# Neighbour-list keys as a minimum of two terms made by ScalarE and TensorE

## The edit

The key becomes the minimum of two terms. ScalarE writes the word times 2 to the power 20 into the key buffer (`key_scale`). TensorE, right after the word matmuls, puts the base into a second range of 256 columns of the same bank by a matmul over one row of ones, and adds the words to it by the same eight matmuls once more. VectorE then does one operation (minimum) in place of two. `key_scale` of a tile waits for its words and for the key buffer, and stands at these places in ScalarE's order:

- tile 0: after the exp of step 4 of the first additive layer; tile 1: after step 7
- tile 2 and tile 3: the same in the second additive layer
- tiles 4, 5, 6: after the last exp of the head groups 0, 1, 2 (half 15)
- tile 7: after half 9 of head group 3
- graphs 0 and 1: right after `adj_T`

```diff
+        wbaseb = sb("wbaseb", [1, NW], BF16)
...
-            V.tensor_copy(wbase[:, :], wbase[:, :].bitcast(I32))
+            V.tensor_copy(wbaseb[:, :], wbase[0:1, :].bitcast(I32))
...
             def make_key(g, t, bank):
 
                 to = key[:, t // 2 % 2, t % 2, :]
-                dve.wait_ge(words_full.sem, words_full.of(g, t + 1))
-                V.scalar_tensor_tensor(out=to, in0=ps[:, bank, 0:NW], scalar=0.0, in1=wbase[:, :], op0=ALU.is_gt,
-                                       op1=ALU.mult).then_inc(key_based.sem, 1)
-                dve.wait_ge(key_based.sem, key_based.of(g, t + 1))
-                V.tensor_tensor(to, to, ps[:, bank, 0:NW], ALU.add).then_inc(key_made.sem, 1)
+                dve.wait_ge(key_scaled.sem, key_scaled.of(g, t + 1))
+                V.tensor_tensor(to, to, ps[:, bank, NW:2 * NW], ALU.min).then_inc(key_made.sem, 1)
...
+            def key_scale(g, t, bank):
+
+                act.wait_ge(words_full.sem, words_full.of(g, t + 1))
+                if t >= 4:
+                    act.wait_ge(list_steps.sem, list_steps.of(g, 2 * ((t // 2 - 2) * TK + TOPS)))
+                elif not_first(g):
+                    act.wait_ge(list_steps.sem, list_steps.before(g, 2 * ((t // 2 + 2) * TK + TOPS)))
+                A.activation(key[:, t // 2 % 2, t % 2, :], ps[:, bank, 0:NW], ACT.Copy,
+                             scale=2.0 ** 20).then_inc(key_scaled.sem, 1)
...
                     if half == 12:
                         ahead(adj_T, t, ABANK)
+                    if half == 15:
+                        ahead(key_scale, t, ABANK)
...
                 for jt in range(T):
-                    last = M(ps[:, bank, jt * JW:(jt + 1) * JW], adjT[:, jt * P:(jt + 1) * P], wgt[:, :],
-                             start=True, stop=True)
+                    M(ps[:, bank, jt * JW:(jt + 1) * JW], adjT[:, jt * P:(jt + 1) * P], wgt[:, :], start=True, stop=True)
+                M(ps[:, bank, NW:2 * NW], onesb[0:1, :], wbaseb[:, :], start=True, stop=False)
+                for jt in range(T):
+                    last = M(ps[:, bank, NW + jt * JW:NW + (jt + 1) * JW], adjT[:, jt * P:(jt + 1) * P], wgt[:, :],
+                             start=False, stop=(jt == T - 1))
                 last.then_inc(words_full.sem, 1)
```

More of the change, by code:

```diff
@@ L234, in build @@
         words_full = count("words_full", T)
-        key_based = count("key_based", T)
+        key_scaled = count("key_scaled", T)
         key_made = count("key_made", T)
@@ L1144, in bits_first @@
                         ahead(adj_bits, 1)
+                    elif jt == 4:
+                        ahead(key_scale, 0, ABANK)
                     elif jt == 7:
                         ahead(adj_T, 1, ABANK)
+                        ahead(key_scale, 1, ABANK)
                 def bits_second(jt):
@@ L1153, in bits_second @@
                     elif jt == 4:
+                        ahead(key_scale, 2, ABANK)
                         ahead(adj_bits, 3)
@@ L1156, in bits_second @@
                         ahead(adj_T, 3, ABANK)
+                        ahead(key_scale, 3, ABANK)
                     else:
@@ L1213, in masks @@
                         ahead(adj_T, 7, ABANK)
+                    if half == 9:
+                        ahead(key_scale, 7, ABANK)
                     if half == 14:
@@ L1233, in tile @@
                     adj_T(g, t, MXB + t % 2)
+                    key_scale(g, t, MXB + t % 2)
                 load_mask(a, 0)
```

## The computation

```python
mask = A != 0
pri = -jnp.arange(N, dtype=jnp.float32)
scores = jnp.where(mask, pri, neg_inf)
vals, idx = jax.lax.top_k(scores, 25)
feats = jax.vmap(lambda x, i: x[i])(X, idx)
agg = feats.max(axis=2)          # of the valid ones; 0 joins where degree <= 25
```

## Where the time went without the edit

| what | value |
|---|---|
| time, median of 3 runs | 2851.29 us (2845.53 to 2852.54) |
| the profiled execution: its time, its span | 2850.19 us, 2848.3 us |
| TensorE matmul busy | 2102.0 us (74%) |
| VectorE busy | 1983.9 us (70%) |
| ScalarE busy | 1236.1 us (43%) |
| GpSimd busy | 1579.7 us (55%) |
| chain of waits that ended last, by engine | TensorE 56%, VectorE 14%, issue 11%, ScalarE 9%, GpSimd 7% |
| mean granted TensorE clock | 0.863 of full speed |
| VectorE, base times (word > 0), L548, x64 | median 424 ns |
| VectorE, plus word, L551, x64 | median 421 ns |
| TensorE, word matmuls L1277, x512 | 23.7 us busy, 181 ns mean of one |
| VectorE idle before L548, waiting for L1277 | 88.0 us in 40 waits |

### Its profile

How to read it: one execution, slowest core, us unless ns; L and a number is a source line. 1 busy time by engine, 2 the same in 40 slices (tenths; PEclk the granted TensorE clock), 3 DMA queues, 4 the chain that set the end, 5 groups by cost and what they waited for, 6 DMA issues and landing times.

```text
span 2848.3 us, 41080 instructions
## 1 busy us (share of the span) xinstructions
PE 2102.0 (74%) x12074; PEld 1038.6 (36%) x12074; DVE 1983.9 (70%) x6081; ACT 1236.1 (43%) x1521; POOL 1579.7 (55%) x1608
## 2 busy tenths in 40 slices
PE   2111576987789876987689876987689876987698
PEld 1100353335423453335423452335423552334323
DVE  8433567876788777876788777877788667735563
ACT  3200332674336632673336532573337522572254
POOL 4777777746677366736676366737676367200000
PEclk9999976997779976998779876998779986997799
DMA  5556447724574345624574345534583247310010
GB/s 167 115 64 50 83 68 105 85 77 87 75 107 85 80 67 96 84 77 81 85 96 91 76 66 97 82 97 62 84 96 94 38 47 102 26 52 1 22 24 8
DMA packets 121935, 213.58 MB, mean 75 GB/s; under 512 B 41508, under 2 KB 67240, under 8 KB 121704
## 3 DMA queue, kind: packets, MB, share of 16 engines
q0 software_dynamic: 51200, 104.96, 33.8%
q1 hardware_dynamic: 61288, 72.35, 8.0%
q10 hardware_dynamic: 9216, 33.56, 3.5%
HBM read 176.75 MB, written 8.39 MB: 65 GB/s over the span
## 4 chain that ended last, share of the span: by engine, by line
PE 56%; DVE 14%; issue 11%; ACT 9%; POOL 7%; DMA 2%; SPq 1%; ACTq 0%; DVEq 0%; POOLq 0%
PE ps L1434 8%; PE ps L1541 8%; POOL rows L435 7%; PE ps L1528 7%; PE ps L1530 7%; PE ps L1504 7%; PE ps L1447 3%; DVE junk L818 3%; ACT U L1120 3%; PE ps L1449 2%; ACT outT L988 2%; PE ps L1490 2%; PE ps L1392 1%; ACT U L1106 1%; DMA U<-ones 1%
## 5 line engine op out<-in xcount | busy, mean ns | idle before, releaser
L435 POOL DMA_INDIRECT rows<-hscr,idx x1600 | 1578.5, 987 | 863.7 <-issue 791.8
L1120 ACT ACTIVATE U<-ps 128x1024 f32<-128x1024 f32 x512 | 521.7, 1024 | 352.9 <-PE ps L1530 345.7
L826 DVE CUSTOM_DVE_ANT_0 junk<-ps,mb 128x512 bf16<-128x512 f32 x768 | 511.2, 691 | 141.9 <-PE ps L1504 136.2
L1528 PE MATMUL ps<-U 99*128 99x512 bf16 x1024 | 396.6, 387 | 17.9 <-ACT U L1106 15.8
L1530 PE MATMUL ps<-mT,identbig 128*128 128x512 fp8e4 x1024 | 394.5, 385 | 0.0
L1504 PE MATMUL ps<-U 96*128 96x512 bf16 x768 | 298.2, 390 | 12.7 <-DVE mxp L826 4.8
L1541 PE MATMUL ps<-U,vaug 128*17 128x512 f32 x2048 | 270.1, 598 | 36.2 <-ACT U L1120 35.6
L1434 PE MATMUL ps<-haug,U 128*128 128x131 f32 x2048 | 274.0, 293 | 0.0
L1434 PEld LDWEIGHTS ps<-haug,U 128*128 128x128 f32 x2048 | 272.7, 207 | 3.4
L753 DVE SCALAR_TENSOR_TENSOR U<-U,dcs,ps 128x1024 f32<-128x1024 f32 x128 | 163.2, 1277 | 132.4 <-PE ps L1449 78.5
L1333 PE MATMUL ps<-ident,agg 128*128 128x128 f32 x64 | 22.0, 344 | 264.4 <-DVE xA L663 170.3
(11 more groups left out here) (182 smaller groups left out, 3045.0 us busy)
## 6 DMA issues: line engine op xcount, KB each, us to landing
adjk<-in_adj SPq DMA_DIRECT2D x64, 512.0 KB
adjm<-in_adj ACTq DMA_DIRECT2D x64, 512.0 KB
rows<-hscr,idx POOLq DMA_INDIRECT x1600
U<-parts SPq DMA_DIRECT2D x768, 32.0 KB
x<-in_x SPq DMA_DIRECT2D x8, 512.0 KB, 5.3
hscr<-hA SPq DMA_DIRECT2D x8, 512.0 KB, 5.6
out_x<-U SPq DMA_DIRECT2D x8, 512.0 KB, 3.6
U<-ones SPq DMA_DIRECT2D x64, 6.0 KB
```

Source lines behind the costliest of these rows:

```text
L435: pool.indirect_dma_start(out=rows[:, t % 2, k * C:(k + 1) * C], out_offset=None, in_=hscr[par][:, :], in_offset=bass.IndirectOffsetOnAxis ...
L826: V.tensor_tensor_reduce(out=junk[:, 0, n * HALF:(n + 1) * HALF], in0=ps[:, MXB + n, :], in1=mb[:, t, n * HALF:(n + 1) * HALF], scale=1.0, ...
L1120: A.activation(PT3[:, n % 2, 2 * m:2 * m + 2, :], ps[:, 2 * m:2 * m + 2, :], ACT.Exp).then_inc(p_ready.sem, 1)
L1528: M(o, stackk[0:KS, h, k * P:(k + 1) * P], stackq[0:KS, h, ih * HALF:(ih + 1) * HALF], start=True, stop=False)
```

## Expected

TensorE was taken to set the pace where lists are made (56% of the chain). 2.6 + 3 + 0.8 - 0.4 = 6 us a graph, 36 for six, less 5 in the start: +31, 2880 us, 8 in 10 between 2858 and 2898.

## On the chip

The kernel now needs 2.2% more time.

The changed kernel took 2916.03 us (median of 4 runs, 2909.66 to 2921.69) against 2850.94 us before (4 runs), a ratio of 1.0225 with a 95% interval of 1.0208 to 1.0242: 65 us slower.

The account below looks back on a forecast made before the run.

Parts of the forecast that it names:

- That it would be slower, and where: Between head groups, tile 4's key ends 2 us later, reduction and maxima behind it; slower by over 0.3%: chance 0.80.
- The size of the stall: TensorE stalls 1 to 2 us from head group 0 to 1 and the same from 1 to 2.
- the forecast +31: Whole kernel: 6 us a graph, 36 us for six graphs, with perhaps 5 us back in the start.
- TensorE's added work: Eight more word matmuls and 256 columns: about 0.33 us a tile, 2.6 us a graph, nearly all on the path.
- ScalarE's copy at its other places: Other two head groups: some 0.4 us each on the path; key behind the second additive layer gives back 0.4 us.
- What comes back: In the start, where VectorE makes lists of two graphs, perhaps 5 us come back.
- The other side: TensorE's waits swallow added matmuls, row reductions wait for the gather: 2841 us; faster by over 0.3% had chance 0.08.

Follow-up runs that it names:

- the wait alone: Kernel before, no matmul added: ScalarE's scaled copy goes to a never-read buffer, VectorE waits for it, then makes the key with two operations; 2905.91 us, ratio 1.0193.

## Looking back

### Why the prediction was wrong

The main cause of the 65 us is the order at two places of each of six graphs: VectorE's key stood ahead of its row reduction and of the next head group's maxima, and now waited for a ScalarE copy that was queued behind the last exp of a head group. With that copy moved two exps earlier and nothing else changed the kernel took 2858.67 us in place of 2916.03. With the wait alone, put into the kernel before without one added matmul, it took 2905.91 us against 2850.57.

- **That it would be slower, and where.** Right. The forecast named the boundary between two head groups, with tile 4's key 2 us later and the row reduction and the maxima behind it. At the first boundary of graph 2 the key ended 0.73 us after the end of the head group's last exp, and 1.13 us ahead of it before the change: 1.9 us later. VectorE's maxima began 4.68 us after the end of that exp, before the change 2.85 us after it: 1.8 us later.
- **The size of the stall.** The forecast had 1 to 2 us of TensorE stall at each of two boundaries, 3 us a graph. TensorE's waits there were 0.24 to 0.36 us before and 1.8 to 2.0 us after, 19.5 us more over twelve boundaries, 3.2 us a graph. This term held.
- **The step that failed: a stall was priced at its own length.** The sum ended at the stall. But at 10 of the 12 stalls TensorE's granted clock fell to half, for 3.4 us at four and 6.8 us at six of them, in a stretch where TensorE sets the pace: 512-column matmuls of 0.63 in place of 0.38 us. The two intervals from one boundary to the next that had the stall and no fall grew by 2.3 us, those with 3.4 us of half clock by 4.0 to 4.2, those with 6.8 us by 5.2 to 5.5 us. Over the twelve, 53.4 us less 19.5 us of stall and the 6 us by which these intervals stayed longer than before even with the copy moved earlier leaves about 28 us for the clock, nearly the whole gap between the forecast +31 and the measured +65. The half clock of the ten falls adds up to about 54 us, of which half, 27 us by this estimate, is lost where TensorE sets the pace: the same size by another way. That the falls hang on the stalls is shown: with the copy earlier (2858.67 us), or with the reduction put before the key (2865.85 us), stalls and falls both went from these places; with the wait alone both came back. The split into 19.5 and 28 us is worked out from the traces; no run held the clock up with all stalls in place, and the two intervals without a fall are the nearest to it.
- **TensorE's added work.** Forecast 0.33 us a tile from the spacing of the nearest matmuls. Measured 0.50: the first eight small matmuls now took 0.30 us to the next start, the row of bases 0.21, the second eight 0.21. Alone, these matmuls cost 16 us over the kernel, which is the forecast's 2.6 us a graph for six graphs, but by luck, as errors offset each other: 48 tiles at 0.50 us are 24 us, of which the six graphs showed 18.5 us in the profiled execution, and the last graph's first additive layer, where none of them run, came out 4.8 us shorter with them (below). In the changed kernel 36 of the 48 tiles lie outside the twelve intervals, 18 us at 0.50 us each, which is about the 16 us that the six graphs grew by there.
- **ScalarE's copy at its other places.** The forecast had 0.8 us a graph for it in the other two head groups, less 0.4 us given back behind the second additive layer. With the wait alone the six graphs grew by 4.7 us outside the twelve intervals, 0.8 us a graph where the forecast had 0.4 in all; no run splits it further.
- **What comes back.** Forecast about 5 us in the start; the first attention stage began at 324.4 us in place of 325.4, so 1 us: GpSimd was busy with the gather for 229 of the first 324 us in both. Nor did the saved VectorE operation cover the 16 us that the matmuls cost. What it is worth stays open: with the copy earlier the kernel took 8 us less than with the added matmuls alone on two VectorE operations (2858.67 against 2866.41), but with the reduction put before the key, which saves the operation too, it took 2865.85 us, as much as without the saving.
- **The other side.** The forecast named a way to 2841 us: waits swallow the matmuls and the reduction waits for the gather. Neither held: the added matmuls alone cost 16 of the 24 us that they take of TensorE's queue, and at both boundaries of graph 2 the reduction started 0.3 us after the key's operation did, so it waited for the key, not for the gather.

The Trainium skill, "TensorE: Matmul & The Clock Gate", section "Step-by-step: what each phase is for", says that matmuls stay in program order and only weight loads are pulled ahead. On the order the trace agrees: at the first boundary of graph 2 the attention matmul behind the stalled scores ran at 1191.79, after a stall of 1.81 us, though the last thing it needed, the copied maxima rows, was there at 1188.48.

### What to carry to other kernels

When an operation is handed to another engine, the price is not its duration but when that engine's queue comes to it, and what stands behind the receiver in its own queue. Give it the earliest slot at which its input exists, or put independent work ahead of the receiver; either one was worth 50 to 57 us here, on a change that looked for 27 us of busy time. It only took the harm away: neither kernel was faster than the kernel before.

Where TensorE sets the pace, price a stall at its length and then look at the granted clock of the windows behind it: here a stall of 1.8 to 2.0 us cost up to 5 us.

### What the runs showed of the hardware that wasn't expected

- The clock can fall with no long idle time: the longest single wait shown at the second boundary of graph 2 was 1.82 us, with short ones ahead of it, TensorE being busy for 2.78 of 5 us. At the same place before it was busy for 3.94 of 5 us, and the clock stood at full speed. A stall of 1.81 us at the first boundary of the same graph left it at full speed too, so the same stall came with a fall in one place and without one in another; with the wait alone, the stalls of 2.3 to 2.4 us came with a fall 12 times in 12.
- In the last graph, which makes no lists, the stretch from the first additive layer's maxima to the end of its logits took 34.2 us after and 39.0 us before. It was 34.1 to 34.2 us in all three other kernels with the added matmuls, and 39.0 us with the wait alone. Of the stretch, 17.1 us were at half clock before and 5.5 us after (the windows of before, then of after):

```profile
2552.00:2591.00 39.00, 34.98 (x201) 23.19 (x201) 21.68 (x36) 13.62 (x16) 0.00 (x0) 0.78 0.00 0
2621.31:2655.51 34.20, 30.91 (x202) 22.03 (x201) 21.68 (x36) 13.63 (x17) 0.00 (x0) 0.92 0.00 1
```

What in the added matmuls, none of which run in this graph, sets it, stays open; it is worth 5 us for the changed kernel.
